# Last chunk of a layer emptied by ScalarE alone, batch-norm statistics aggregated per chunk pair, the loop over layers written out on all engines

## Chip, cores and metric

The kernel runs on one core of one Trainium2 chip. The time is the device time of one execution in microseconds (us); before the change the median of 3 runs is 1800.4 us (1799.3 to 1807.34).

## What is computed

A small vision tower on 64 images of 64 x 64. First a Fourier operator with four layers, then, on its output, layer norm and a linear attention block, then layer norm and a mixture of 8 experts. The change touches the four Fourier layers only. Each layer adds a product in the frequency domain (24 x 12 modes) and a product over channels, and then normalizes each of the 32 channels over all images and pixels:

```python
for i in range(L):                                   # L = 4
    x1 = _fourier_layer(v, W1, W2)                   # rfft2, 24 x 12 modes mixed over channels, irfft2
    x2 = jnp.einsum('bcxy,cd->bdxy', v, w_w[i]) + w_b[i][None, :, None, None]
    v = x1 + x2
    mean = jnp.mean(v, axis=(0, 2, 3), keepdims=True)
    var = jnp.var(v, axis=(0, 2, 3), keepdims=True)
    v = (v - mean) * jax.lax.rsqrt(var + BN_EPS)
    v = v * bn_g[i][None, :, None, None] + bn_b[i][None, :, None, None]
    if i < L - 1:
        v = jax.nn.relu(v)
out = jnp.einsum('bcxy,cu->bxyu', v, q_w) + q_b
```

The mean and variance need the whole of v, so no image of the next layer can be transformed before the last one of this layer has been counted.

## The kernel before

The images are worked on in 8 chunks of 8 images (`CHUNKS`), taken in 4 pairs (`PAIRS`). A chunk of v is 4.2 MB (128 partitions x 8192 fp32), so the field lives in DRAM (`u_scratch`) and passes through SBUF in quarters of 1.05 MB (`QUART`).

A layer has these stages. *Forward*: for each chunk ScalarE applies scale, shift and relu of the batch norm (`relu_forward`, L1031), TensorE transforms over x (`xd`, L698), VectorE turns the result (L1213), TensorE transforms over y (`yd`, L709), and both ScalarE and VectorE empty its banks. *Mix*: the product with the spectral weights (`mix`, L722). *Inverse*: for each chunk, GpSimd stages the spectrum (L1492), TensorE turns it (`back`, L737), transforms over x (`idftx`, L746) and over y together with the channel product (`out`, L760 and L765 or L770). While the `out` jobs of one chunk run, `back` and `idftx` of the next are interleaved; `inverse_jobs` gives the order, and `INV_LAST` is the last pair of a layer, whose second chunk has `out` jobs only. Layer 0 has a cheaper start (`FIELD`) in place of the forward stage.

The matmul results go to 8 PSUM banks. Job j of a segment uses bank j mod 8, and `owner` says which engine empties it: ScalarE the even ones, VectorE the odd ones (all `xd` are VectorE's). The engines run on counters: TensorE waits until `act_job` and `dve_job` say that a bank is empty, ScalarE and VectorE until `pe_job` says that it is full. The `out` banks go to SBUF with the bias added (L1005 on ScalarE, L1167 on VectorE).

VectorE also takes `bn_stats` of every 512 columns of v (L1179), 256 in a layer, each some jobs after the emptying (`statistics`). At the end of a layer, `batch_norm` waits for all, makes one `bn_aggr` over 768 columns (L1245), sends mean and variance through TensorE (L788, L790: a product with `avg`, which averages over the four partition groups of a channel), ScalarE takes the square root (L1059), and a dozen steps on one column lead to scale and shift (`sc`, `scf`; L1272 is the last). `sc_ready` then releases ScalarE's relu.

All transfers of v are issued by SyncE and GpSimd, each in its own fixed order. SyncE, in the inverse stage, stores a finished quarter (`store`, L482) and refills the buffer (`refill`, L472) once its bn_stats are counted and the store has landed. At the start of a loop pass it stores the last pair's chunks and loads the first two of the forward stage (`forward_loads`, L393). SyncE loads partitions 0 to 63 of a chunk there, GpSimd partitions 64 to 127. The loads of chunk 2 and on wait for the last store of the layer (`v_out[1]`) and for the `xd` jobs that free their buffer.

The loop over layers: layer 0 is written out (`m is None`), layers 1 to 3 are the three passes of a hardware loop, `Fori(0, LAYERS - 1)`, on each of the five engines, with counts and addresses computed from the loop register. The last layer's end is followed by the read-out (L817, `a_ready`) and the tail. A wait that `stop_for` makes has a second instruction behind it, which counts on another semaphore (L351, L352).

Of the kernel before, what the change touches and what calls it, by code (L numbers as in the profile page):

```python
# [17 lines left out]
ALU = mybir.AluOpType  # L18
# [26 lines left out]
V_ACT = 2 * 4 * CHUNKS  # L45
BN_STEPS = 16
BN_EPS = 1e-5
# [70 lines left out]
def owner(seg, j):  # L118
    return 1 if seg[j][0] == "xd" else j % 2

# [64 lines left out]
def build(nc, x_f, x_t, c_pos, p_t, p_e, w_bd, w_b, spec_w, bn_g, bn_b, q_bd, q_b, wqkv, wout, wgate, w1t, w2t, b1, bg, b2,  # L185
          c_fx, c_fyt, c_g, c_gy, c_gi, c_fyi, c_id, c_avg, c_ones, c_image, c_pick, c_row, out):
    ctx = ExitStack()
    with ctx:
# [35 lines left out]
        stats = sb("stats", CHUNKS * 16 * 6)  # L224
        bnw = sb("bnw", 16)
        wb_now = sb("wb_now", 1)
        sc = sb("sc", 2)
# [216 lines left out]
        def _(sp):  # L444
# [14 lines left out]
            def weights(m):  # L459
                cols = GS * M * 2 * C  # L460
                src = spec_w[:, 0:cols] if m is None else spec_w[:, bass.ds(m * cols + cols, cols)]
                sp.dma_start(w_mix, src).then_inc(w_in, 16)
# [61 lines left out]

            with sp.Fori(0, LAYERS - 1) as m:

                before = Counts(*(m * n + z for n, z in zip(N_LAYER, inv_pair(None, PAIRS - 1))))
                for q in range(4):
                    store(INV_LAST, before, PAIRS - 1, 0, q)

                def first():
                    sp.dma_start(gx[:, :], c_g[bass.ds(m, 1)].rearrange("a p n -> (a p) n")).then_inc(g_in, 16)
                    store(INV_LAST, before, PAIRS - 1, 1, 0)

                def second():
                    for q in range(1, 4):
                        store(INV_LAST, before, PAIRS - 1, 1, q)

                def third():
                    for dst, src in ((wconv[:, :], w_bd[bass.ds(m + 1, 1)]), (gi[0:96, :], c_gi[bass.ds(m + 1, 1)])):  # L540
                        sp.dma_start(dst, src.rearrange("a p n -> (a p) n")).then_inc(wc_in, 16)
# [70 lines left out]
        def _(pe):  # L612
# [161 lines left out]
            def inverse(m):  # L774
                run(MIX, at_mix(m), m)
                run(INV_FIRST, at_inv(m), m)
                a, d = done_after(inv_pair(m, 0), INV_PAIR, -1)
                stop_for(pe, "pe", act_job, a)
                stop_for(pe, "pe", dve_job, d)
                for i in range(PAIRS - 1):  # L780
                    run(INV_PAIR, inv_pair(m, i), m, i)
                run(INV_LAST, inv_pair(m, PAIRS - 1), m, PAIRS - 1)

                a, d = done_after(plus(at_inv(m), N_INV), INV_LAST, -1)
                pe.wait_ge(act_job, a)
                pe.wait_ge(dve_job, d)
                pe.wait_ge(bn_agg, layer(m) + 1)
                pe.matmul(bank[7][:, 0:1], avg[:, :], bnw[:, 0:1], start=True, stop=True).then_inc(bn_mm, 1)  # L788
                pe.wait_ge(bn_dev, layer(m) + 1)
                pe.matmul(bank[7][:, 8:9], avg[:, :], bnw[:, 2:3], start=True, stop=True).then_inc(bn_mm, 1)  # L790
                pe.wait_ge(bn_diag, layer(m) + 1)
                pe.matmul(bank[7][:, 16:48], pick_c[:, :], sc_diag[:, :], start=True, stop=True).then_inc(bn_mm, 1)
                stop_for(pe, "pe", sc_ready, layer(m) + 1)

            run(FIELD, Counts(0, 0, 0), None)
            inverse(None)
            with pe.Fori(0, LAYERS - 1) as m:
                pe.wait_ge(g_in, m * 16 + 16)
# [198 lines left out]
        def _(act):  # L997
# [69 lines left out]
            inverse(None)  # L1067
            with act.Fori(0, LAYERS - 1) as m:
                act.wait_ge(sc_ready, m + 1)
# [81 lines left out]
        def _(dve):  # L1151
# [28 lines left out]

            def statistics(seg, base, i, job):

                kind, c = job[0], job[1]
                at_end = seg is INV_LAST and c == 1
                if kind == "out" and job[3] == 3:
                    g = job[2]
                    if at_end and g == 0:
                        for bq in (3, 2):
                            stat(seg, base, i, 0, 3, bq)
                    for bq in (1, 0, 3, 2) if at_end else (1, 0) if g == 3 else ():  # L1190
                        stat(seg, base, i, c, g, bq)
                elif seg is not INV_FIRST and kind == "back" and job[2:] == (BQ - 1, 1):
# [3 lines left out]
                    elif i > 0:  # L1196
                        for bq in (3, 2):
                            stat(INV_PAIR, earlier(base), i - 1, 1, 3, bq)
                    for bq in (1, 0, 3, 2):
                        stat(seg, base, i, c - 1, 0, bq)  # L1200
                elif seg is not INV_FIRST and kind == "idftx" and job[2] in (3, 7):
                    for bq in (1, 0, 3, 2):
                        stat(seg, base, i, c - 1, job[2] // 4 + 1, bq)

            def earlier(base):
# [8 lines left out]

            def run(seg, base, i=0):

                for j, job in enumerate(seg):
# [9 lines left out]
                    if job[0] in ("out", "back", "idftx"):  # L1227
                        statistics(seg, base, i, job)

            def batch_norm(m, wait_at):  # L1230
# [10 lines left out]
                def column(k):  # L1241
                    return chan[:, k:k + 1] if m is None else chan[:, bass.ds(m + (k + 1), 1)]

                stop_for(dve, "dve", stat_done, n * (16 * CHUNKS) + 16 * CHUNKS)
                step(dve.bn_aggr(bnw[:, 0:2], stats[:, :]))  # L1245
                dve.sem_inc(bn_agg, 1)
                dve.wait_ge(bn_mm, n * 3 + 1)
                step(dve.tensor_copy(bnw[:, 5:6], bank[7][:, 0:1]))
                step(dve.tensor_tensor(bnw[:, 6:7], bnw[:, 0:1], bnw[:, 5:6], ALU.subtract))
                step(dve.scalar_tensor_tensor(out=bnw[:, 2:3], in0=bnw[:, 6:7], scalar=bnw[:, 6:7],  # L1250
                                              in1=bnw[:, 1:2], op0=ALU.mult, op1=ALU.add))
                dve.sem_inc(bn_dev, 1)
                dve.wait_ge(bn_mm, n * 3 + 2)
                step(dve.tensor_scalar(bnw[:, 3:4], bank[7][:, 8:9], BN_EPS, None, ALU.add))
                dve.sem_inc(bn_var, 1)
# [20 lines left out]
            def inverse(m):  # L1276
                run(MIX, at_mix(m))
                run(INV_FIRST, at_inv(m))
                for i in range(PAIRS - 1):
                    run(INV_PAIR, inv_pair(m, i), i)  # L1280
                run(INV_LAST, inv_pair(m, PAIRS - 1), PAIRS - 1)

            dve.sem_inc(dve_job, 4)
            dve.wait_ge(const_in, CONST_READY)
            link(dve.tensor_copy(wb_now[:, 0:1], chan[:, 0:1]))
# [200 lines left out]
        def _(pool):  # L1486
# [40 lines left out]
def _constants():  # L1527
# [146 lines left out]
```

## Time and profile before

| | |
|---|---|
| median of 3 runs | 1800.4 us |
| profiled execution | 1805.84 us, span 1804.0 us, 55653 instructions |
| TensorE busy (matmul) | 1482.3 us, 82% |
| VectorE | 1094.3 us, 61% |
| ScalarE | 962.9 us, 53% |
| GpSimd | 115.2 us, 6% |
| DMA, 16 engines | 398.95 MB, queue of SyncE 57.9%, queue of GpSimd 11.1% |
| mean granted TensorE clock | 0.86 |

Busy time is summed over stages, each of which has another limit. By the page's 40 slices of 45.1 us, TensorE is at 8 or 9 tenths through the inverse stages, and the DMA engines stand at 9 tenths from the end of one inverse stage to the end of the next forward stage. A layer takes some 385 us: 100 to 120 forward, 50 mix, 190 inverse. In the page and the answers a name such as area_x<-bank is the tensor written and the tensor read; area_v and area_x are the two v buffers of the inverse stage, area_o and area_v those of the forward stage.

### The profile page before, as it was taken

Reading aid. Unit: us, or ns where it says so; the run is one execution under the profiler, and the core shown is the slowest. Engines: PE = TensorE matmul, PEld = TensorE weight load, DVE = VectorE, ACT = ScalarE, POOL = GpSimd, SP = SyncE. Lnnn points to the kernel's source line nnn. Section 1 sums busy time; section 2 is a strip of 40 time slices with the busy share of each in tenths; the row PEclk is TensorE's granted clock in tenths of the full one; section 3 lists DMA queues with packets and bytes.
Section 4 is the critical chain, followed back from the end, with each engine's and each line's share of the span. In section 5 each row is a group of like instructions: output and inputs, shape, how many; then the busy total and the mean of one; then the engine's idle time right before and its main releaser. Section 6 shows DMA issues by size and latency. Waiting matters only on the chain.

```text
span 1804.0 us, 55653 instructions
## 1 busy us (share of the span) xinstructions
PE 1482.3 (82%) x23398; PEld 1096.1 (61%) x23398; DVE 1094.3 (61%) x1716; ACT 962.9 (53%) x1460; POOL 115.2 (6%) x143
## 2 busy tenths in 40 slices
PE   6889995788799884788899856887999862686998
PEld 6778882556578762556787732666777610665444
DVE  1358887464388785563588765543788831753555
ACT  1334334684477655872676637854777511322565
POOL 0010100110000000100101001100000003000000
PEclk9889997698699995897899976985999976685999
DMA  3026689996289999992599999972799966100551
GB/s 134 3 75 237 212 309 264 251 257 212 96 299 365 318 329 277 260 283 87 202 344 342 353 283 267 272 245 97 262 342 350 370 219 186 44 1 30 166 169 35
DMA packets 170157, 398.95 MB, mean 221 GB/s; under 512 B 22768, under 2 KB 25328, under 8 KB 156848
## 3 DMA queue, kind: packets, MB, share of 16 engines
q1 hardware_dynamic: 162224, 344.99, 57.9%
q0 software_dynamic: 7680, 50.34, 11.1%
q8 instruction: 190, 3.11, 0.7%
q14 instruction: 63, 0.52, 0.1%
HBM read 267.23 MB, written 128.06 MB: 219 GB/s over the span
## 4 chain that ended last, share of the span: by engine, by line
PE 57%; DMA 21%; DVE 6%; issue 6%; ACT 5%; SPq 4%; DVEq 0%; ACTq 0%
PE bank L746 10%; PE bank L760 10%; PE bank L709 7%; DMA area_o<-u_scratch 6%; PE bank L722 5%; DMA area_v<-u_scratch 5%; DMA u_scratch<-area_v 5%; PE bank L737 4%; DMA u_scratch<-area_x 4%; PE bank L770 3%; PE bank L918 3%; PE bank L941 3%; SPq L436 2%; PE bank L765 2%; PE bank L698 2%
## 5 line engine op out<-in xcount | busy, mean ns | idle before, releaser
L746 PEld LDWEIGHTS bank<-gi,area_pt 96*64 96x64 f32 x4096 | 225.8, 138 | 56.2 <-issue 48.7
L746 PE MATMUL bank<-gi,area_pt 96*64 96x128 f32 x4096 | 240.6, 276 | 8.6 <-ACT area_pt L999 7.8
L1161 DVE COPY area_x<-bank 128x288 f32<-128x288 f32 (+1 forms) x128 | 73.2, 572 | 203.9 <-PE bank L709 142.6
L1031 ACT ACTIVATE area_o<-area_o,scf 128x512 f32<-128x512 f32 x192 | 139.0, 805 | 56.4 <-DMA area_o<-u_scratch 39.6
L1179 DVE BATCH_NORM_STATS2 stats<-area_v 128x6 f32<-128x512 f32 x256 | 159.1, 677 | 7.5 <-ACT area_v L1005 7.5
L1179 DVE BATCH_NORM_STATS2 stats<-area_x 128x6 f32<-128x512 f32 x256 | 158.8, 677 | 4.2 <-ACT area_x L1005 4.2
L1031 ACT ACTIVATE area_v<-area_v,scf 128x512 f32<-128x512 f32 x192 | 139.7, 806 | 23.8 <-DMA area_v<-u_scratch 23.8
L1161 DVE COPY area_pt<-bank 96x384 f32<-96x384 f32 (+1 forms) x192 | 107.6, 594 | 71.1 <-PE bank L746 55.1
L1005 ACT ACTIVATE area_v<-bank,wb_now 128x512 f32<-128x512 f32 x128 | 80.9, 683 | 113.9 <-PE bank L770 65.4
L760 PEld LDWEIGHTS bank<-fyi,area_x 64*128 64x128 f32 x2048 | 120.7, 189 | 31.4 <-issue 20.4
L760 PE MATMUL bank<-fyi,area_pt 64*128 64x128 f32 x2048 | 131.5, 278 | 5.1 <-DVE area_pt L1161 5.1
L1005 ACT ACTIVATE area_x<-bank,wb_now 128x512 f32<-128x512 f32 x128 | 80.9, 683 | 102.1 <-PE bank L770 60.3
L760 PE MATMUL bank<-fyi,area_x 64*128 64x128 f32 x2048 | 132.9, 280 | 1.7 <-DVE area_x L1167 1.1
L760 PEld LDWEIGHTS bank<-fyi,area_pt 64*128 64x128 f32 x2048 | 119.3, 188 | 24.4 <-issue 14.7
L722 PE MATMUL bank<-area_x,area_s 32*32 32x128 f32 x4608 | 97.1, 392 | 37.3 <-issue 31.0
L1213 DVE STREAM_TRANSPOSE area_pt<-bank 128x512 f32<-128x512 f32 x96 | 91.7, 1059 | 53.6 <-PE bank L698 53.5
L698 PE MATMUL bank<-area_o,gx 64*32 64x512 f32 x768 | 68.5, 779 | 56.6 <-ACT area_o L1031 32.8
L1464 DVE TENSOR_TENSOR area_pt<-area_pt,area_x 128x1024 f32<-128x1024 f32 x64 | 75.7, 1225 | 63.3 <-ACT area_pt L1143 51.5
L1038 ACT ACTIVATE area_v<-area_v,sc 128x2048 f32<-128x2048 f32 x48 | 100.3, 2089 | 25.9 <-DMA area_v<-u_scratch 25.9
L1038 ACT ACTIVATE area_x<-area_x,sc 128x2048 f32<-128x2048 f32 x48 | 100.5, 2094 | 17.8 <-DMA area_x<-u_scratch 17.6
L722 PEld LDWEIGHTS bank<-area_x,area_s 32*32 32x32 f32 x4608 | 73.1, 130 | 60.2 <-issue 54.0
L709 PEld LDWEIGHTS bank<-fyt,area_o 64*128 64x128 f32 x1536 | 97.1, 205 | 18.6 <-DVE area_pt L1213 14.4
(191 smaller groups left out, 2309.0 us busy)
## 6 DMA issues: line engine op xcount, KB each, us to landing
u_scratch<-area_v SPq DMA_DIRECT2D x60, 1024.0 KB, 8.9
u_scratch<-area_x SPq DMA_DIRECT2D x60, 1024.0 KB, 9.9
area_v<-u_scratch SPq DMA_DIRECT2D x53, 1024.0 KB, 8.8
area_x<-u_scratch SPq DMA_DIRECT2D x53, 1024.0 KB, 8.1
area_o<-u_scratch POOLq DMA_DIRECT2D x48, 512.0 KB, 16.4
area_o<-u_scratch SPq DMA_DIRECT2D x48, 512.0 KB, 22.2
area_v<-u_scratch POOLq DMA_DIRECT2D x48, 512.0 KB, 18.9
area_v<-u_scratch SPq DMA_DIRECT2D x48, 512.0 KB, 21.5
```

The lines of the kernel that those rows point to most:

```text
L698: mm = pe.matmul(four[oh][bq * 32:(bq + 1) * 32, :], gx[rows, bq * 32:(bq + 1) * 32], src[:, 4 * r:4 * r + 4, bq], start=True, stop=True)
L709: mm = pe.matmul(four[2 * h + e][:, k * 96:(k + 1) * 96], spec[c % 2][rows, src:src + P], fyt[rows, part * 96:(part + 1) * 96], start=(par ...
L722: mm = pe.matmul(four[k][t * C:(t + 1) * C, kyg * P:(kyg + 1) * P], w_mix[rows, at:at + C], xs[rows, x_at:x_at + P], start=(ri == 0), stop ...
L746: mm = pe.matmul(ps[cols, k * P:(k + 1) * P], src[:, 4 * n + k, cols], gi[0:96, h * P:(h + 1) * P], start=True, stop=True)
L760: pe.matmul(to, pix_inv[c][rows, at:at + P], fyi[rows, :], start=(n == 0 and e == 0), stop=False)
L1005: return act.activation(dst, src, ACT.Identity, bias=wb_now[:, 0:1])
L1031: done = act.activation(at, at, ACT.Relu, bias=scf[:, 16 + o:17 + o], scale=scf[:, o:o + 1])
L1038: act.activation(at, at, ACT.Relu, bias=sc[:, 1:2], scale=sc[:, 0:1]).then_inc(v_act, 1)
L1161: return dve.tensor_copy(dst, src)
L1179: dve.bn_stats(stats[:, cols], outs(c, g, bq)).then_inc(stat_done, 1)
L1213: return dve.transpose(dst, src)
L1464: dve.tensor_tensor(hid, hid, cb[:, at:at + 512].unsqueeze(1).to_broadcast([P, 2, 512]), ALU.mult)\
```

## The change

Three parts, on one kernel.

1. `owner` gives all 16 `out` jobs of the last chunk of a layer to ScalarE. VectorE then has only their `bn_stats`, in the order of the banks.
2. `bn_aggr` runs once per chunk pair over 192 columns into `parts` (mean and variance of four pairs, and a ninth column that holds 4 x epsilon). Three of the four run inside the inverse stage, on VectorE between the last `bn_stats` of a pair and the first of the next; the fourth at the end. The means are averaged over partition groups and pairs by TensorE and a reduce; squared deviations, variances and epsilon are summed by a second product and a second reduce. There is one chained step less.
3. `Fori` over layers becomes a Python loop on TensorE, ScalarE, VectorE, GpSimd and SyncE, so that layers 1 to 3 stand in the code three times, with constants where registers were.

```diff
-BN_STEPS = 16
+BN_STEPS = 15
@@ owner
-    return 1 if seg[j][0] == "xd" else j % 2
+    if seg[j][0] == "xd":
+        return 1
+    return 0 if seg is INV_LAST and seg[j][0:2] == ("out", 1) else j % 2
@@ sync
-            with sp.Fori(0, LAYERS - 1) as m:
+            for m in range(LAYERS - 1):
...
@@ tensor
-                pe.wait_ge(bn_agg, layer(m) + 1)
-                pe.matmul(bank[7][:, 0:1], avg[:, :], bnw[:, 0:1], start=True, stop=True).then_inc(bn_mm, 1)
+                pe.wait_ge(bn_agg, layer(m) * PAIRS + PAIRS)
+                pe.matmul(bank[7][:, 0:2 * PAIRS], avg[:, :], parts[:, 0:2 * PAIRS], start=True, stop=True).then_inc(bn_mm, 1)
                 pe.wait_ge(bn_dev, layer(m) + 1)
-                pe.matmul(bank[7][:, 8:9], avg[:, :], bnw[:, 2:3], start=True, stop=True).then_inc(bn_mm, 1)
+                pe.matmul(bank[7][:, 16:16 + 2 * PAIRS + 1], avg[:, :], parts[:, :], start=True, stop=True).then_inc(bn_mm, 1)
...
-            with pe.Fori(0, LAYERS - 1) as m:
+            for m in range(LAYERS - 1):
@@ scalar
-            with act.Fori(0, LAYERS - 1) as m:
+            for m in range(LAYERS - 1):
@@ vector, statistics
-                    for bq in (1, 0, 3, 2) if at_end else (1, 0) if g == 3 else ():
+                    for bq in range(4) if at_end else (1, 0) if g == 3 else ():
...
                     elif i > 0:
                         for bq in (3, 2):
                             stat(INV_PAIR, earlier(base), i - 1, 1, 3, bq)
+                        aggregate(n, i - 1)
...
+            def aggregate(n, i):
+
+                stop_for(dve, "dve", stat_done, n * (16 * CHUNKS) + (i + 1) * 32)
+                dve.bn_aggr(parts[:, 2 * i:2 * i + 2], stats[:, i * 192:(i + 1) * 192]).then_inc(bn_agg, 1)
@@ vector, batch_norm
-                stop_for(dve, "dve", stat_done, n * (16 * CHUNKS) + 16 * CHUNKS)
-                step(dve.bn_aggr(bnw[:, 0:2], stats[:, :]))
-                dve.sem_inc(bn_agg, 1)
+                mean = parts[:, 0:2 * PAIRS].rearrange("p (i a) -> p a i", a=2)[:, 0]
+                aggregate(n, PAIRS - 1)
                 dve.wait_ge(bn_mm, n * 3 + 1)
-                step(dve.tensor_copy(bnw[:, 5:6], bank[7][:, 0:1]))
-                step(dve.tensor_tensor(bnw[:, 6:7], bnw[:, 0:1], bnw[:, 5:6], ALU.subtract))
-                step(dve.scalar_tensor_tensor(out=bnw[:, 2:3], in0=bnw[:, 6:7], scalar=bnw[:, 6:7],
-                                              in1=bnw[:, 1:2], op0=ALU.mult, op1=ALU.add))
+                step(dve.tensor_reduce(bnw[:, 5:6], bank[7][:, 0:2 * PAIRS].rearrange("p (i a) -> p a i", a=2)[:, 0], AX.X, ALU.add))
+                step(dve.tensor_scalar(mean, mean, bnw[:, 5:6], None, ALU.subtract))
+                step(dve.tensor_tensor(mean, mean, mean, ALU.mult))
                 dve.sem_inc(bn_dev, 1)
                 dve.wait_ge(bn_mm, n * 3 + 2)
-                step(dve.tensor_scalar(bnw[:, 3:4], bank[7][:, 8:9], BN_EPS, None, ALU.add))
+                step(dve.tensor_reduce(bnw[:, 3:4], bank[7][:, 16:16 + 2 * PAIRS + 1], AX.X, ALU.add))
...
-            with dve.Fori(0, LAYERS - 1) as m:
+            for m in range(LAYERS - 1):
@@ gpsimd
-            with pool.Fori(0, LAYERS - 1) as m:
+            for m in range(LAYERS - 1):
@@ constants
-    avg = np.kron(np.ones((XQ, XQ)), np.eye(C)) / XQ
+    avg = np.kron(np.ones((XQ, XQ)), np.eye(C)) / (XQ * PAIRS)
```

## Rows read from the trace of the kernel before

**Rows 1.** The page, part 4: shares of the chain that ended last, by engine.
```profile
PE 57%; DMA 21%; DVE 6%; issue 6%; ACT 5%; SPq 4%; DVEq 0%; ACTq 0%
```

**Rows 2.** Timeline at layer 1's end: start us, duration us, instructions [idle before, releaser].
```profile
664.40 1.26 ACT L1005 ACTIVATE area_x<-bank,wb_now 128x512 f32<-128x512 f32 x2 [1.79 <-PE bank L770]
...
669.75 1.14 PE L770 MATMUL bank<-area_x,wconv 32*32 32x512 f32 x32
...
671.08 1.26 ACT L1005 ACTIVATE area_x<-bank,wb_now 128x512 f32<-128x512 f32 x2 [2.14 <-PE bank L770]
...
674.92 2.46 DVE L1179 BATCH_NORM_STATS2 stats<-area_x 128x6 f32<-128x512 f32 x4
677.53 3.62 DVE L1245 BATCH_NORM_AGGREGATE bnw<-stats 128x2 f32<-128x768 f32 x1
...
686.66 0.19 DVE L1272 COPY scf<-bank 128x32 f32<-128x32 f32 x1 [0.40 <-PE bank L792]
```

**Rows 3.** Windows of 5 us behind layer 0's end; last columns: PEclk, DMA share, GB/s.
```profile
305.00:310.00 5.00, 3.58 (x32) 0.26 (x16) 2.44 (x3) 5.00 (x8) 0.00 (x0) 0.50 1.09 361
...
355.00:360.00 5.00, 5.00 (x76) 5.00 (x76) 0.00 (x0) 3.93 (x7) 0.00 (x0) 0.79 1.01 270
```

**Rows 4.** Timeline, forward stage of layer 1: chunk 2's loads by SyncE, ScalarE's waits.
```profile
309.75 5.94 SPq L393 DMA_DIRECT2D area_o<-u_scratch  x4
...
333.51 2.93 ACT L1031 ACTIVATE area_o<-area_o,scf 128x512 f32<-128x512 f32 x4 [9.24 <-DMA area_o<-u_scratch]
...
337.48 2.93 ACT L1031 ACTIVATE area_o<-area_o,scf 128x512 f32<-128x512 f32 x4 [1.05 <-DMA area_o<-u_scratch]
```

**Rows 5.** DMA queues from 275 to 285 us: packets, MB, share of 16 engines.
```profile
q1 hardware_dynamic: 739, 2.52, 100.0%
```

**Rows 6.** Chain of waits between layers 1 and 2: start us, us, what.
```profile
680.73 18.57 DMA u_scratch<-area_x
...
700.81 28.71 DMA area_o<-u_scratch
```

**Rows 7.** Timeline within an inverse pair of layer 1: VectorE's copies, TensorE's next group.
```profile
548.12 1.39 DVE L1167 TENSOR_SCALAR area_v<-bank,wb_now 128x512 f32<-128x512 f32 x2
...
550.56 1.86 PEld L760 LDWEIGHTS bank<-fyi,area_pt 64*128 64x128 f32 x32 [0.17 <-ACT area_x L1038]
```

**Rows 8.** Timeline of SyncE at the first jump back, and at the loop's exit.
```profile
643.72 5.43 SPq L472 DMA_DIRECT2D area_x<-u_scratch  x2
654.55 5.60 SPq L482 DMA_DIRECT2D u_scratch<-area_v  x4
...
1409.03 6.39 SPq L472 DMA_DIRECT2D area_x<-u_scratch  x2
1415.89 10.61 SPq L556 DMA_DIRECT2D area_o<-u_scratch  x6
```

**Rows 9.** Timeline: ScalarE's first relu after the batch norm, layers 0 and 1.
```profile
301.59 11.39 ACT L1031 ACTIVATE area_o<-area_o,scf 128x512 f32<-128x512 f32 x16 [3.24 <-DVEq L1273]
...
689.93 11.39 ACT L1031 ACTIVATE area_o<-area_o,scf 128x512 f32<-128x512 f32 x16 [6.25 <-issue]
```

**Rows 10.** The page, part 3: one of the two instruction queues.
```profile
q8 instruction: 190, 3.11, 0.7%
```

**Rows 11.** Timeline of GpSimd in the inverse stage of layer 1.
```profile
588.64 1.63 POOL L1492 COPY area_s<-area_o 128x1728 f32<-128x1728 f32 x1 [20.64 <-PE bank L737]
```

**Rows 12.** Windows of 5 us at the two jumps back (columns as in rows 3).
```profile
650.00:655.00 5.00, 5.00 (x104) 3.87 (x102) 3.56 (x6) 3.41 (x4) 0.00 (x0) 1.00 0.66 228
655.00:660.00 5.00, 5.00 (x98) 3.93 (x96) 4.78 (x8) 4.05 (x5) 0.00 (x0) 1.00 0.93 341
...
1035.00:1040.00 5.00, 5.00 (x101) 3.87 (x99) 4.48 (x7) 3.43 (x6) 0.00 (x0) 1.00 0.71 227
1040.00:1045.00 5.00, 5.00 (x102) 3.87 (x99) 3.63 (x6) 4.76 (x4) 0.00 (x0) 1.00 0.57 212
```

**Rows 13.** Chain of waits behind the last layer.
```profile
1454.59 8.75 PE bank L817 x56
```

More of the change, by code:

```diff
@@ L225, in build @@
         bnw = sb("bnw", 16)
+        parts = sb("parts", 2 * PAIRS + 1)
         wb_now = sb("wb_now", 1)
@@ L460, in weights @@
                 cols = GS * M * 2 * C
-                src = spec_w[:, 0:cols] if m is None else spec_w[:, bass.ds(m * cols + cols, cols)]
+                src = spec_w[:, layer(m) * cols:(layer(m) + 1) * cols]
                 sp.dma_start(w_mix, src).then_inc(w_in, 16)
@@ L531, in first @@
                 def first():
-                    sp.dma_start(gx[:, :], c_g[bass.ds(m, 1)].rearrange("a p n -> (a p) n")).then_inc(g_in, 16)
+                    sp.dma_start(gx[:, :], c_g[m]).then_inc(g_in, 16)
                     store(INV_LAST, before, PAIRS - 1, 1, 0)
@@ L539, in third @@
                 def third():
-                    for dst, src in ((wconv[:, :], w_bd[bass.ds(m + 1, 1)]), (gi[0:96, :], c_gi[bass.ds(m + 1, 1)])):
-                        sp.dma_start(dst, src.rearrange("a p n -> (a p) n")).then_inc(wc_in, 16)
+                    for dst, src in ((wconv[:, :], w_bd[m + 1]), (gi[0:96, :], c_gi[m + 1])):
+                        sp.dma_start(dst, src).then_inc(wc_in, 16)
                 forward_loads(sp, "sp", m, 0, (first, second, third))
@@ L1179, in stat, with statistics @@
                 dve.bn_stats(stats[:, cols], outs(c, g, bq)).then_inc(stat_done, 1)
-            def statistics(seg, base, i, job):
+            def statistics(n, seg, base, i, job):
                 kind, c = job[0], job[1]
@@ L1213, in turn, with run @@
                 return dve.transpose(dst, src)
-            def run(seg, base, i=0):
+            def run(seg, base, i=0, n=None):
                 for j, job in enumerate(seg):
@@ L1227, in run @@
                     if job[0] in ("out", "back", "idftx"):
-                        statistics(seg, base, i, job)
+                        statistics(n, seg, base, i, job)
             def batch_norm(m, wait_at):
@@ L1241, in column @@
                 def column(k):
-                    return chan[:, k:k + 1] if m is None else chan[:, bass.ds(m + (k + 1), 1)]
-                stop_for(dve, "dve", stat_done, n * (16 * CHUNKS) + 16 * CHUNKS)
-                step(dve.bn_aggr(bnw[:, 0:2], stats[:, :]))
-                dve.sem_inc(bn_agg, 1)
+                    return chan[:, n + k:n + k + 1]
+                mean = parts[:, 0:2 * PAIRS].rearrange("p (i a) -> p a i", a=2)[:, 0]
+                aggregate(n, PAIRS - 1)
                 dve.wait_ge(bn_mm, n * 3 + 1)
-                step(dve.tensor_copy(bnw[:, 5:6], bank[7][:, 0:1]))
-                step(dve.tensor_tensor(bnw[:, 6:7], bnw[:, 0:1], bnw[:, 5:6], ALU.subtract))
-                step(dve.scalar_tensor_tensor(out=bnw[:, 2:3], in0=bnw[:, 6:7], scalar=bnw[:, 6:7],
-                                              in1=bnw[:, 1:2], op0=ALU.mult, op1=ALU.add))
+                step(dve.tensor_reduce(bnw[:, 5:6], bank[7][:, 0:2 * PAIRS].rearrange("p (i a) -> p a i", a=2)[:, 0], AX.X, ALU.add))
+                step(dve.tensor_scalar(mean, mean, bnw[:, 5:6], None, ALU.subtract))
+                step(dve.tensor_tensor(mean, mean, mean, ALU.mult))
                 dve.sem_inc(bn_dev, 1)
                 dve.wait_ge(bn_mm, n * 3 + 2)
-                step(dve.tensor_scalar(bnw[:, 3:4], bank[7][:, 8:9], BN_EPS, None, ALU.add))
+                step(dve.tensor_reduce(bnw[:, 3:4], bank[7][:, 16:16 + 2 * PAIRS + 1], AX.X, ALU.add))
                 dve.sem_inc(bn_var, 1)
@@ L1279, in inverse @@
                 for i in range(PAIRS - 1):
-                    run(INV_PAIR, inv_pair(m, i), i)
-                run(INV_LAST, inv_pair(m, PAIRS - 1), PAIRS - 1)
+                    run(INV_PAIR, inv_pair(m, i), i, layer(m))
+                run(INV_LAST, inv_pair(m, PAIRS - 1), PAIRS - 1, layer(m))
             dve.sem_inc(dve_job, 4)
+            link(dve.memset(parts[:, 2 * PAIRS:2 * PAIRS + 1], PAIRS * BN_EPS))
             dve.wait_ge(const_in, CONST_READY)
```

## The prediction, made before the changed kernel ran

> **What bounds the kernel now.** I read the page's chain first [rows 1]: TensorE has just over half of it and transfers to and from u_scratch a fifth, so the limit changes from stage to stage, and the change must be priced at each of the four layer ends. The order of time there is: last output groups on TensorE, their emptying, bn_stats, one bn_aggr, a chain of small steps, then ScalarE's relu of chunk 0 and the forward x transform.
>
> The timeline of such an end, layer 1's, shows what is late [rows 2]. TensorE's last group ends at 669.75+1.14 = 670.89. VectorE, which empties two banks and takes four bn_stats per group, ends its statistics at 674.92+2.46 = 677.38 and the aggregate at 677.53+3.62 = 681.15; the last small step ends at 686.85. ScalarE empties its two banks of a group in 1.26 us and then idles 1.79 us, so it has room for the other two.
>
> Then I looked at what the next stage waits for. In stretches of 5 us the DMA share is about 1.0 in all 17 from 275 us (end of layer 0) to 360, and after the ends of layers 1 and 2 likewise; two of the 17 rows stand for them [rows 3]. In the steady forward stage the rate is some 270 GB/s. The loads of a chunk (8 x 512 KB) are issued from 309.75 on, ScalarE gets the first quarter at 333.51, 24 us later, and the next 4 us behind, each time after a wait for DMA [rows 4]. Their rate is 252 GB/s also where SyncE's queue has the engines alone, 2.52 MB in 10 us at 100% [rows 5], so this is work that the 16 engines have to do, not a gap between requests. The chain runs over the last chunk's store (18.57 us to landing) and the load behind it (28.71 us), not over the batch norm [rows 6]. So from the first three layer ends on, the DMA engines set the time up to the end of the forward stage; behind the last layer there is no forward stage, and the chain goes straight from bn_aggr into the read-out.
>
> **The change part by part.**
>
> *(a) ScalarE empties the last chunk alone.* Two banks take 1.26 us, so four take 2.5, against 1.79+1.26 = 3.05 us that TensorE needs per group [rows 2]. At that pace ScalarE would begin the last group at 664.40+2x3.05 = 670.5; it begins at 671.08, since TensorE waits for banks that VectorE empties late: 0.6 us that go. New: TensorE ends at 670.3, ScalarE at 673.0, VectorE's last bn_stats (2.46/4 = 0.6) at 673.7 instead of 677.4. Saved 3.7 us. VectorE needs 2.46 us per group then, and keeps up. SyncE's stores of this chunk wait for the emptying: the first group's is ready 1.2 us later than now (two more banks), the last's some 2 us earlier; both lie in a stretch in which the DMA engines have a backlog, so I cost both at 0.
>
> *(b) Aggregate per pair.* The 768-column bn_aggr takes 3.62 us. No row shows one of 192 columns; the bounds are 0.19 us (a small step) and 3.62. I take a fixed 0.19 plus a quarter of the rest: 1.05 us. Saved at the end: 2.6 us. Of the small steps, copy, subtract, multiply-add and the add of epsilon become reduce, subtract, multiply and reduce over at most nine columns, and the two products get 8 and 9 columns instead of 1. The step over 32 columns still takes 0.19 us, so I cost this at 0, within 0.2 either way. (a) and (b) together: **6.3 us per layer end**.
>
> Three aggregates per layer move into the inverse stage, on VectorE between two old and four new bn_stats. Each adds 1.05 plus about 0.15 us for the wait on its own statistics and 0.1 of issue, some 1.3 us. Queued behind are the four bn_stats and then VectorE's share of the next output group, copies that end at 548.12+1.39 = 549.51 and whose banks TensorE needs at 550.56 [rows 7]: a cover of 1.05 us. So TensorE is 0.25 us late each time. In layers 1 and 2 the stretch behind is held by DMA anyway; in layers 0 and 3 I count 3 x 0.25 each, **1.5 us lost**. With no cover it would be 12 x 1.3 = 16 us.
>
> *(c) Loops written out.* At the two jumps back, SyncE is late: in layer 1 it ends its last refill at 643.72+5.43 = 649.15 and issues the next store, whose data are ready, at 654.55, 5.4 us later. At the exit of the loop, after layer 3, the same gap is 1415.89 - 1415.42 = 0.5 us [rows 8]. ScalarE likewise: before its first relu it idles 3.24 us at the loop's entry, released by the batch norm, and 6.25 us at the first jump, by "issue" [rows 9]. So a jump costs SyncE 4.9 us and ScalarE 3.0; unrolled, both go, and if the gaps aren't the jump's, nothing goes. The Trainium skill (Runtime: NRT & Kernel Launch, Instruction fetch mechanics) says that prefetch is sequential and a taken branch outside the window must fetch its target first; by that rule the gaps go in full, and the sum is the one below.
>
> The code is fetched anew on each pass already: its larger queue moved 3.11 MB [rows 10] for the page's 55653 executed instructions, 56 bytes each. Written-out code therefore doesn't raise that traffic, and waits against registers become waits against constants. GpSimd waits 20.64 us for TensorE from one of its 1.63 us copies to the next; of this row there are four alike, two in layer 0 (no registers) and two in layer 1 [rows 11]. A chunk takes 22.3 us in both, so constants gain 0 in the bulk; bounds 0 and 1 us per layer.
>
> **What of it reaches the end.** Layer 0's end: 6.3 us earlier, but no DMA stretch is idle, and chunk 2's loads wait for the last chunk's store, not for the batch norm. Worth 0. Layer 1's end: 6.3 + 3.0 us on ScalarE, worth 0 for the same reason; SyncE's 4.9 us, however, meet idle DMA engines: shares 0.66 and 0.93 of 5 us are 1.7 + 0.35 = **2.0 us** of idle time, which the stores can fill [rows 12]. Layer 2's end: 0.71 and 0.57 are 3.6 us idle; but a group comes only every 3.05 us, while its 1.05 MB would go out in 2.9 (at the 361 GB/s of [rows 3]); over four groups some 0.5 us stay: **3.1 us**. Layer 3's end: the whole **6.3 us**, for the read-out at 1454.59 follows the small steps directly, and its first two chunks lie on chip [rows 13].
>
> Sum: 2.0 + 3.1 + 6.3 - 1.5 = **9.9 us**. The profiled execution (1805.84 us, span 1804.0) would become 1795.9. It lies 5.4 us above the median of 1800.4, and the three runs spread over 8 us, since how long the inverse stages stall on DMA differs; against the median I get **1790**.
>
> **The rivals.**
>
> *All ends count.* If the forward stage were held by the delay from request to data rather than by the engines' work, an earlier release would shift everything. Then 4 x 6.3 + 2 x 3.0 - 1.5 = 30 us, **1770**; half of it 1780. For it: some 270 GB/s there, against 361 in one of the stretches of [rows 3]. Against it: a share of 1.0, and quarters that arrive 4 us apart though they were issued 2 us apart. The Trainium skill (DMA: Bandwidth & Descriptors, Specifications) puts the HBM limit of a core at about 358 GB/s; by it the forward stage would have a quarter to spare, which is this rival's case; the 361 of that stretch agrees with the figure within 1%. 18%.
>
> *Only the tail counts.* SyncE starts its stores earlier and then waits for TensorE's later groups, the DMA engines are idle a little later instead, and the cover of the aggregates is used up: 6.3 minus 0 to 3, **1796**. 25%. In it also the case that the gaps at the jumps are not the jump's, and stay.
>
> *Slower: a 192-column aggregate costs what a 768-column one does.* Then each of the twelve takes 3.6 us amid the inverse stage, 2.8 us beyond the cover (3.62 + 0.25 - 1.05 [rows 7]). Layers 0 and 3, where TensorE sets the pace, give 17 us, the other two up to 17 more; the ends save only 3.7. 1800.4 + 17 to 34 - 3.7 - 5.1 is 1809 to 1826, say **1815**. It decides from a duration of about 1.6 us on, where 12 losses of 0.8 us eat the gain. Against it: 3.62 us are nineteen times a small step, so most of it must go with the columns. 5%.
>
> **How the numbers follow.** Forecast 52%, all ends 18%, tail only 25%, slower 5%. Predicted 1790. Half a percent, 9 us, is about what a measurement of this kernel can tell from no change, and the forecast lies only just beyond it: of its 52 I give 36 to faster and 16 to the same. With all ends 54% faster (18 of 18), with tail only 25 + 16 = 41% the same, 5% slower. The range leaves out the slow case and the deeper half of "all ends", and takes in half a percent of scatter around tail only: 1775 to 1800.
>
> **What would show it.** Right: aggregates of about 1.0 us; statistics end some 3.4 us after TensorE's last group; SyncE's gap at layers 1 and 2 under 1 us; after the batch norm of layers 0 to 2, ScalarE or TensorE idle longer on area_v and area_o loads, with the forward stage's length from store to last load unchanged; the read-out 6 us closer behind the last layer's last group. Wrong: DMA shares clearly under 1.0 before and a forward stage that starts and ends 6 to 9 us earlier (all ends), a chunk period above 22.3 us in layer 0 (cover gone), or inverse stages of layers 1 and 2 whose DMA stalls change by more than 3 us, which I can't foresee.

## The result, and the profile after

| | before | changed |
|---|---|---|
| median, 12 runs each | 1801.3 us | 1793.2 us |
| lowest and highest | 1792.4, 1812.5 | 1783.6, 1811.8 |
| profiled execution (span) | 1805.84 (1804.0) | 1790.48 (1788.6) |

The ratio is 0.9944, with a 95% interval of 0.9916 to 0.9972: about 10 us faster, 5 to 15. A second set of runs gave 0.9961 (0.9931 to 0.9990). One run of the changed kernel in the first set, two in the second and one in the repeat of the delayed kernel below lie more than 1.5% above the fastest of their set, count as a slower state and are left out of the ratios; with them in, plain means give 0.9953, 0.9974 and 0.9947. The two profiled spans differ by 15.4 us, more than the runs do, so I compare stage lengths over several profiles below and not the spans.

The page of the changed kernel, parts 1 and 4, against the table and [rows 1]:

```profile
span 1788.6 us, 53058 instructions
...
PE 1475.6 (82%) x23398; PEld 1098.0 (61%) x23398; DVE 1072.7 (60%) x1697; ACT 979.3 (55%) x1492; POOL 115.2 (6%) x143
...
PE 63%; DMA 17%; ACT 6%; DVE 5%; issue 4%; SPq 4%; DVEq 0%; ACTq 0%; POOLq 0%
```

ScalarE has 32 instructions more, the eight banks in each of four layers that VectorE gave up. In all there are 2595 instructions fewer: registers and loop control that the constants replace.

The timeline at layer 1's end in the changed kernel (start us, duration us, instructions, idle before), which answers to [rows 2] and [rows 9]:

```profile
655.67 2.42 ACT L1008 ACTIVATE area_x<-bank,wb_now 128x512 f32<-128x512 f32 x4 [0.64 <-PE bank L773]
...
660.46 1.14 PE L773 MATMUL bank<-area_x,wconv 32*32 32x512 f32 x32
...
661.78 2.42 ACT L1008 ACTIVATE area_x<-bank,wb_now 128x512 f32<-128x512 f32 x4 [0.64 <-PE bank L773]
662.61 2.47 DVE L1182 BATCH_NORM_STATS2 stats<-area_x 128x6 f32<-128x512 f32 x4 [0.58 <-ACT area_x L1008]
665.23 1.02 DVE L1212 BATCH_NORM_AGGREGATE parts<-stats 128x2 f32<-128x192 f32 x1
...
671.65 0.19 DVE L1279 COPY scf<-bank 128x32 f32<-128x32 f32 x1 [0.56 <-PE bank L795]
671.93 11.39 ACT L1034 ACTIVATE area_o<-area_o,scf 128x512 f32<-128x512 f32 x16 [3.10 <-DVEq L1280]
...
689.41 8.57 ACT L1034 ACTIVATE area_v<-area_v,scf 128x512 f32<-128x512 f32 x12 [6.09 <-DMA area_v<-u_scratch]
```

ScalarE empties four banks in 2.42 us of the 3.05 us that a group takes, VectorE's statistics follow 0.8 us behind, and end 3.5 us after TensorE's last output, where it was 6.5 (677.38 - 670.89). From there to the last small step it takes 6.8 us where it was 9.5. ScalarE's relu starts 0.1 us after that step, not 3 us. And then, on chunk 1, it waits 6.09 us for DMA. Before the change it waited 0.50 us there:

```profile
701.82 8.57 ACT L1031 ACTIVATE area_v<-area_v,scf 128x512 f32<-128x512 f32 x12 [0.50 <-DMA area_v<-u_scratch]
```

Counted from TensorE's last output, chunk 0's relu starts 8.7 us sooner than before (10.3 us instead of 19.0), chunk 1's only 3.1 us sooner (27.8 instead of 30.9). The difference, 5.6 us, is this longer wait; most of the gain of this layer end went there.

SyncE at the same place, in answer to [rows 8]:

```profile
639.75 0.36 SPq L475 DMA_DIRECT2D area_x<-u_scratch  x1
640.29 11.13 SPq L485 DMA_DIRECT2D u_scratch<-area_v  x4
```

The gap between the last refill and the first store is 640.29 - 640.11 = 0.2 us, where it was 5.4. But the four stores behind it are now issued over 11.1 us, where it was 5.6 [rows 8]: SyncE waits for TensorE's groups between them. The last is out 10.2 us ahead of TensorE's last output, before the change 10.7 us ahead of it, so only the first ones go sooner.

The last layer's end, TensorE's last output group and the start of the read-out, first before the change (its read-out starts at 1454.59 [rows 13]), then changed:

```profile
1435.60 1.14 PE L770 MATMUL bank<-area_x,wconv 32*32 32x512 f32 x32
```

```profile
1426.78 1.14 PE L773 MATMUL bank<-area_x,wconv 32*32 32x512 f32 x32
...
1439.80 5.23 PE L820 MATMUL bank<-area_v,a 128*32 128x512 f32 x32 [0.31 <-DVEq L1354]
```

The read-out starts 17.9 us behind the last output before, and 11.9 us behind it in the changed kernel: 6.0 us sooner.

### The profile page after: what moved, and what is told of

It is laid out like the page before. It is cut to its first block, busy times and chain, and to the rows that moved or that the text cites. A ratio compares the mean times of both kernels' runs of the same rounds, so it can differ in the third digit from the quotient of the medians.

```text
span 1788.6 us, 53058 instructions
## 1 busy us (share of the span) xinstructions
PE 1475.6 (82%) x23398; PEld 1098.0 (61%) x23398; DVE 1072.7 (60%) x1697; ACT 979.3 (55%) x1492; POOL 115.2 (6%) x143
## 3 DMA queue, kind: packets, MB, share of 16 engines
q0 software_dynamic: 7680, 50.34, 11.1%
## 4 chain that ended last, share of the span: by engine, by line
PE 63%; DMA 17%; ACT 6%; DVE 5%; issue 4%; SPq 4%; DVEq 0%; ACTq 0%; POOLq 0%
PE bank L763 12%; PE bank L749 11%; PE bank L712 8%; PE bank L725 6%; DMA area_o<-u_scratch 5%; PE bank L773 5%; PE bank L740 4%; DMA u_scratch<-area_x 4%; DMA area_v<-u_scratch 4%; PE bank L921 3%; PE bank L944 3%; DMA u_scratch<-area_v 3%; PE bank L768 2%; SPq L439 2%; PE bank L692 2%
## 5 line engine op out<-in xcount | busy, mean ns | idle before, releaser
L1008 ACT ACTIVATE area_x<-bank,wb_now 128x512 f32<-128x512 f32 x160 | 99.3, 684 | 89.9 <-PE bank L773 51.9
L1002 ACT ACTIVATE area_x<-bank 128x288 f32<-128x288 f32 (+1 forms) x128 | 62.3, 508 | 101.8 <-PE bank L712 72.4
L712 PEld LDWEIGHTS bank<-fyt,area_o 64*128 64x128 f32 x1536 | 101.7, 213 | 25.2 <-issue 14.4
L712 PE MATMUL bank<-fyt,area_o 64*128 64x96 f32 x1536 | 104.6, 299 | 13.8 <-issue 11.6
## 6 DMA issues: line engine op xcount, KB each, us to landing
area_o<-u_scratch POOLq DMA_DIRECT2D x48, 512.0 KB, 16.5
area_o<-u_scratch SPq DMA_DIRECT2D x48, 512.0 KB, 20.9
```

The lines of the kernel that those rows point to most:

```text
L712: mm = pe.matmul(four[2 * h + e][:, k * 96:(k + 1) * 96], spec[c % 2][rows, src:src + P], fyt[rows, part * 96:(part + 1) * 96], start=(par ...
L1008: return act.activation(dst, src, ACT.Identity, bias=wb_now[:, 0:1])
```

## The experiments

In each ratio the runs of the kernel before beside it are the base. "Changed" is the kernel after the whole change, at 0.9944 and 0.9961.

**The loops alone.** The kernel before, with the five `Fori` replaced as in the change and nothing else:

```diff
-            with sp.Fori(0, LAYERS - 1) as m:
+            for m in range(LAYERS - 1):
...
```

> The kernel before with its loops over layers written out, and nothing else (part c alone). Theory of the prediction: SyncE's 5 us gap between its last refill and the next store at the ends of layers 1 and 2 shrinks to 0.5 us, ScalarE's relu follows the batch norm within 0.3 us; the DMA engines are idle 2.0 and 3.1 us less. 5 us faster than before (ratio 0.997). Rival, all ends count: 5 + 2 x 3 = 11 us faster (0.994). Rival, gaps are not the jump's: no change, and the gaps stay.

Measured: 1.0001 (0.9980 to 1.0021), no difference. The gap at SyncE is gone all the same (last refill issued at 642.59+0.36 = 642.95, store at 643.13), and ScalarE's relu follows the batch norm at once. So the jumps did cost what the gaps say, and no gain in time can be seen from taking them out, within 4 us either way. In 26 windows of 1 us each, from some 33 to 7 us ahead of the last output, the DMA engines' missing share adds up to 2.4 us before the change and 1.2 here at layer 1's end, 3.7 and 1.8 at layer 2's. Instead of 5.1 us of idle time, 3.1 came back.

**Everything but the loops.** The changed kernel with its five loops as hardware loops again.

```diff
-            for m in range(LAYERS - 1):
+            with sp.Fori(0, LAYERS - 1) as m:
...
```

> The changed kernel with its loops over layers as hardware loops again (parts a and b without c). Theory: only the last layer's end counts, 6.3 - 1.5 = 5 us faster than before (ratio 0.997). Rival, all ends count: 4 x 6.3 - 1.5 = 24 us faster (0.987). The trace of the changed kernel shows 8 us less between the end of layer 0 and the mix of layer 1, where the theory had 0; if that is the batch norm's 6.3 us coming through, it is here too, and the ratio is about 0.993.

Measured: 0.9964 (0.9933 to 0.9995), 6.5 us faster, 1 to 12. The theory's 5 us lie inside, the rival's 24 don't.

**A later batch norm at the first three layer ends, and at the last.** The condition is `n < 3` in one kernel and `n == 3` in the other:

```diff
...
+                if n < 3:
+                    stop_for(dve, "dve", stat_done, (n + 1) * 16 * CHUNKS)
+                    for k in range(2):
+                        delayed[0] += 1
+                        dve.bn_aggr(bnw[:, 8:10], stats[:, :]).then_inc(late, 1)
+                        dve.wait_ge(late, delayed[0])
                 aggregate(n, PAIRS - 1)
```

> The changed kernel with two more bn_aggr of 768 columns ahead of the last aggregate, at the ends of layers 0, 1 and 2 only: 2 x 3.7 = 7.4 us each, 22 us in all. Theory (forward stages are held by the DMA engines' work): costs 0 to 3 us against the changed kernel, ratio to before 0.994 to 0.996. Rival, all ends count: 22 us, ratio 1.006. Part-way, if only layer 0's end counts: 7 us, 0.998.

> The same two more bn_aggr, 7.4 us, at the end of the last layer only. Theory and rival agree that this end counts in full: 7.4 us slower than the changed kernel, ratio to before 0.998. If it costs clearly less, then the read-out is held by something else, and the 6.3 us of the prediction are wrong.

Measured: 0.9980 (0.9951 to 1.0008) for the first three, 1.0001 (0.9977 to 1.0025) for the last. Against the mean of the changed kernel's two ratios, 7.45 us of delay at the last end cost about 0.5%, 9 us give or take 5: all of it. In its trace the read-out starts 19.4 us behind the last output, 7.5 us later than in the changed kernel. The three other ends together got 22 us and cost 0.2 to 0.4%. That left it open whether one of them, layer 0's, lets something through, so I ran it again with the other kernels of the table below.

> Once more the changed kernel with two more bn_aggr (7.4 us) at the ends of layers 0 to 2, for a second profile: the stretch from TensorE's last output of layer 0 to the mix's end of layer 1 was 194.7 us in the first, against 185.2, 187.4, 187.8 and 190.5 in four kernels with a short layer end. If layer 0's end lets the batch norm through, it is 191 us or more again, and the ratio 0.998 to 1.000; if that was scatter, it is 185 to 190, and the ratio 0.994 to 0.997.

Measured: 0.9933 (0.9910 to 0.9957), the same as the changed kernel without delay. The two together say 0.996: 22 us of delay cost nothing that can be seen, and by the intervals at most some 5 us.

The stage lengths in the profiles say the same. From TensorE's last output of a layer to the end of the next layer's mix (GpSimd's first copy), in us:

| profile | layer end lasts | 0 to 1 | 1 to 2 | 2 to 3 |
|---|---|---|---|---|
| before | 15.9 | 193.2 | 190.7 | 191.8 |
| loops alone | 15.9 | 188.6 | 192.0 | 187.6 |
| changed | 10.2 | 185.2 | 189.7 | 197.1 |
| changed, second profile | 10.2 | 187.4 | 195.0 | 193.3 |
| all but the loops | 10.2 | 190.5 | 189.7 | 192.0 |
| delay at the last end only | 10.2 | 187.8 | 191.3 | 191.4 |
| delay at the first three | 17.6 | 194.7 | 189.7 | 188.6 |
| the same, second profile | 17.6 | 189.1 | 194.7 | 197.2 |
| six bn_aggr at the first three | 32.2 | 195.3 | 200.4 | 199.8 |
| half loads | 10.1 | 162.0 | 167.4 | 165.2 |
| half loads, delay | 17.6 | 168.4 | 175.9 | 172.7 |

"Layer end lasts" is from the last output to the last small step. With full loads the stretch is 185 to 197 us whether the batch norm takes 10, 16 or 18 us of it. Its scatter between profiles of like kernels is some 5 us, as large as what the change saves.

**A long delay.** Six `bn_aggr` in place of two.

> As the kernel with two more bn_aggr at the ends of layers 0 to 2, but with six: 6 x 3.7 = 22 us each, 66 us in all. Theory: chunk 2's loads are issued once chunk 7's store has landed and the first x transform is done; in the changed kernel the transform is done some 10 us before the landing, so 10 us of a delay cost nothing and the rest stalls the issue of loads; queued loads of chunk 1 hide some more. 3 x 7 to 12 = 21 to 36 us slower than the changed kernel, ratio 1.006 to 1.014. Rival, all ends count: 66 us, ratio 1.031.

Measured: 1.0062 (1.0030 to 1.0094), 20 us slower than the changed kernel at 66 us of delay, just under the 21 to 36 expected. The slack is larger than the 10 us I had taken: (66 - 20) / 3, some 15 us per layer end; beyond it the delay counts, as its row in the table shows (195 to 200 us).

**The changed kernel again**, for a second profile and ratio:

> The changed kernel once more, for its stage lengths in a second profile and a ratio beside the kernels of this call. Every theory expects the ratio of before, 0.994 within 0.003. The stretch from TensorE's last output of layer 0 to the mix's end of layer 1, 193.2 us before and 185.2 in the changed kernel's first profile, is open: if it is scatter, this profile may have anything from 185 to 194; if it is the batch norm coming through, it has 185 to 188.

Measured: 0.9961 (0.9931 to 0.9990), and 187.4 us in the stretch between layers 0 and 1.

**Half of the forward loads.** This leaves out the second half of each quarter that the forward stage loads; the arithmetic runs on what lay there.

```diff
-                eng.dma_start(v_fwd[p][oh * S:(oh + 1) * S, q * QUART:(q + 1) * QUART], src[:, at:at + QUART])\
+                eng.dma_start(v_fwd[p][oh * S:(oh + 1) * S, q * QUART:q * QUART + QUART // 2], src[:, at:at + QUART // 2])\
```

> The changed kernel with each load of the forward stage cut to its first half: 50 MB less of transfer in three layers, the other half of each quarter is what lay there before. The arithmetic is unchanged in amount, its values are not. Theory (the DMA engines' work holds the forward stage): 50 MB at 250 to 270 GB/s are 185 to 200 us of DMA time less; the forward stages then hang on ScalarE's relu (64 of 0.8 us for 8 chunks, two engines after it) and TensorE, and get 25 to 45 us shorter each: 75 to 130 us faster, ratio 0.93 to 0.96. Rival (delay, not work): under 30 us.

> Half loads as in the kernel before this one, and two more bn_aggr at the ends of layers 0 to 2 (7.4 us each, 22 in all). Theory: with the DMA engines no longer the limit of the forward stage, the batch norm's length counts at these ends: 15 to 22 us slower than half loads alone, where it cost some 6 with full loads. If it costs under 6 again, it is not the DMA work that hides it.

Measured: 0.9499 (0.9472 to 0.9526) without and 0.9608 (0.9581 to 0.9635) with the two added `bn_aggr`. With the DMA engines relieved, the same 22 us of delay cost 0.0109 x 1801 = 19.6 us, give or take 7, and 6.4, 8.5 and 7.5 us in the three stretches of the table. The window in the forward stage of layer 1 with half loads, then the same stage in the changed kernel (last columns: granted clock, DMA share, GB/s):

```profile
340.00:360.00 20.00, 17.32 (x306) 12.50 (x292) 15.93 (x20) 19.86 (x32) 4.10 (x8) 1.00 0.76 188
```

```profile
340.00:350.00 10.00, 5.92 (x64) 3.12 (x58) 7.22 (x8) 9.66 (x18) 2.04 (x4) 0.70 1.02 248
...
400.00:410.00 10.00, 8.69 (x141) 6.46 (x139) 6.23 (x7) 8.07 (x13) 0.00 (x0) 1.00 1.03 287
```

ScalarE is busy for 19.86 of 20 us there: the relu is the next limit, and the batch norm that releases it is then on the path. With full loads the DMA share stays above 1.0. ScalarE is nearly full in some windows there too (9.66 of 10 us in the first row), but in 80 of the 100 us from 310 to 410 in all, against 87 of the 90 us from 300 to 390 with half loads.

**More aggregates inside the inverse stage.** `aggregate` repeats its `bn_aggr` twice more for the first three pairs of each layer:

```diff
...
+                for k in range(2 if i < PAIRS - 1 else 0):
+                    delayed[0] += 1
+                    dve.bn_aggr(bnw[:, 8:10], stats[:, i * 192:(i + 1) * 192]).then_inc(late, 1)
+                    dve.wait_ge(late, delayed[0])
                 dve.bn_aggr(parts[:, 2 * i:2 * i + 2], stats[:, i * 192:(i + 1) * 192]).then_inc(bn_agg, 1)
```

> The changed kernel with each of the twelve aggregates inside the inverse stages taken three times instead of once (two more of 1.02 us plus some 0.1 us of waiting each). Theory: one aggregate fits under TensorE's work (the trace of the changed kernel shows 0.06 us lost per pair in layer 0 where the prediction had 0.25), three do not: about 2.2 us more of VectorE time per place, cover used up, 1.5 to 2.2 us later each in layers 0 and 3, less in 1 and 2 where DMA holds: 9 to 26 us slower than the changed kernel. In layer 0 the stretch between GpSimd's copies grows from 22.3 to some 24 us at three places. Rival, there is room for more: under 4 us.

Measured: 1.0084 (1.0054 to 1.0115), 22 to 25 us slower than the changed kernel. GpSimd's timeline shows the price of the first place in layer 0, first the changed kernel, then this one; the copy lies behind the aggregates:

```profile
187.78 1.63 POOL L1500 COPY area_s<-area_o 128x1728 f32<-128x1728 f32 x1 [20.70 <-PE bank L740]
```

```profile
189.31 1.63 POOL L1506 COPY area_s<-area_o 128x1728 f32<-128x1728 f32 x1 [22.81 <-PE bank L741]
```

The wait for TensorE is 20.64 us before the change [rows 11], 20.70 with one aggregate and 22.81 with three. One fits (0.06 us lost), the next two cost 2.11 us. VectorE's next copy begins 4.15 us behind TensorE's group before the change, 5.27 us with one aggregate and 7.38 with three. So one adds 1.12 us of work and three add 3.23; less what is lost, 0.06 and 2.17 us, both leave a cover of 1.06 us, just about used up by one aggregate.

The other two places of layer 0 cost more, 3.8 and 3.5 us. VectorE's copy is as late there, but TensorE's group behind the wait takes longer. The same group behind the third place, changed kernel, then this one:

```profile
261.16 2.06 PE L763 MATMUL bank<-fyi,area_pt 64*128 64x128 f32 x32
```

```profile
268.54 3.44 PE L764 MATMUL bank<-fyi,area_pt 64*128 64x128 f32 x32 [2.10 <-issue]
```

In this trace the granted clock is 0.5 (1.2 GHz of 2.4) for 3.4 us there, and for 3.4 us behind the second place. Both times TensorE had just waited 2.1 us; behind the first place it waited as long, and the clock stayed at 1.0. So at two of the three places the wait was followed by slower work, which cost up to 1.6 us more.

**Why the forward loads are slow.** Two more kernels. In the first SyncE issues both halves of each load and GpSimd none:

```diff
-                eng.dma_start(v_fwd[p][oh * S:(oh + 1) * S, q * QUART:(q + 1) * QUART], src[:, at:at + QUART])\
-                   .then_inc(f_in[oh][p][q], 16)
+                for k in range(2):
+                    at = k * COLS + q * QUART
+                    eng.dma_start(v_fwd[p][k * S:(k + 1) * S, q * QUART:(q + 1) * QUART], src[:, at:at + QUART])\
+                       .then_inc(f_in[k][p][q], 16)
...
-                forward_loads(pool, "pool", m, 1, (lambda: None,) * 3)
```

> The changed kernel with both halves of each forward load issued by SyncE, none by GpSimd (the same bytes and shapes on one queue). If the slow rate of the forward stage (about 265 GB/s) comes from two queues sharing the engines, it rises towards 400 and the forward stages get up to 35 us shorter each. If it belongs to the transfers themselves, as 252 GB/s where SyncE's half loads ran alone suggests, the rate stays within 10%, and the kernel changes by under 1%, either way: SyncE's loads of chunk 0 lose their head start of 60 us, which costs up to 8 us per layer at its end, but no longer press on the inverse stage before.

Measured: 1.0176 (1.0110 to 1.0242), some 2.2% slower than the changed kernel, where I had allowed for under 1%. The rate in its forward stage is 222 to 230 GB/s at a DMA share of 1.0. Two queues aren't the cause of the slow rate; one alone is slower.

In the second the loads keep their size, place and queue, but have the form of the inverse stage's:

```diff
-                eng.dma_start(v_fwd[p][oh * S:(oh + 1) * S, q * QUART:(q + 1) * QUART], src[:, at:at + QUART])\
+                rows = block_of(c)[4 * q + 2 * oh:4 * q + 2 * oh + 2].rearrange("n p w -> p n w")
+                at = q * QUART + oh * (QUART // 2)
+                eng.dma_start(v_fwd[p][:, at:at + QUART // 2].rearrange("p (n w) -> p n w", n=2), rows)\
```

> The changed kernel with the forward stage's loads in the form of the inverse stage's: the same 512 KB per transfer, on the same queues, at the same places in the order, but onto 128 partitions in pieces of 2 KB instead of onto 64 partitions in pieces of 8 KB. The data then lie in the wrong order, so this changes what is computed; the amount of work is the same. If the form of the transfer sets the 265 GB/s of the forward stage, the rate rises to 350 to 400 and the forward stages get 25 to 45 us shorter each, ratio to before 0.93 to 0.97, as with half loads. If the rate is set by reads from u_scratch in this phase or by the two queues, it stays at 265 and the ratio at 0.995.

Measured: 0.9465 (0.9429 to 0.9501), 96 us faster than the kernel before and some 88 us faster than the changed one. Its windows in the forward stage of layer 1, and its DMA issues (count, KB each, us to landing):

```profile
300.00:310.00 10.00, 6.65 (x56) 1.04 (x64) 7.44 (x8) 10.00 (x15) 2.89 (x4) 0.50 1.05 371
...
340.00:350.00 10.00, 8.66 (x154) 5.75 (x150) 8.61 (x12) 9.85 (x17) 2.89 (x4) 1.00 0.86 302
```

```profile
area_o<-u_scratch POOLq DMA_DIRECT2D x48, 512.0 KB, 8.7
area_o<-u_scratch SPq DMA_DIRECT2D x48, 512.0 KB, 10.0
```

In the changed kernel the same two medians are 16.5 and 20.9 us. From 310 to 320 us this kernel reaches 387 GB/s at a share of 1.04. The rate over the share, some 350 to 370 GB/s here against 213 to 285 in the changed kernel, is what full engines move: in this form the same bytes need about seven tenths of the DMA time. Later the share falls below 1.0 and ScalarE is busy in nearly all of each window, so the rate of those windows isn't the engines' limit. This kernel reads the values in an order that the x transform can't use, so it shows what the form costs and is no finished version.

Two things changed in the form, the number of partitions and the size of the pieces. The other traces tell them apart. The half loads have pieces of 4 KB instead of 8, onto 64 partitions as before: their row above gives 188 / 0.76 = 247 GB/s at a full share, no better than the 243 and 279 of the two rows of full loads under it. And the load of the mix weights puts 2304 KB onto 128 partitions in pieces of 18 KB: it runs at 385 GB/s and a share of 0.98 (412 to 416 us in the changed kernel). So smaller pieces aren't what makes the other form fast. Fast were the loads onto 128 partitions, slow those onto 64; why that is so, no run here shows.

## Why the prediction was right, point by point

- **The size**: 1790 us and 10 us faster were forecast, 1793.2 and 5 to 15 us measured. The sum came out right, but partly by luck, since two of its terms missed in opposite directions. With 0 to 3.1 us for the jumps and 0.2 us for the aggregates it would be 6 to 9 us, which the measurement can't tell from 9.9. So the rival by which only the tail counts isn't excluded: everything but the loops gave 6.5 us, the loops alone nothing that can be seen, and its mechanism, a SyncE that starts its stores sooner and then waits for TensorE's groups, is in the trace.
- **The layer's end, 6.3 us**: statistics end 3.0 us sooner after the last output, the steps behind them are 2.7 us shorter, and the last output itself is no longer late by 0.6. That is 6.3 us; at the last layer's end, where it counts, the read-out follows the last output 6.0 us sooner. The 192-column aggregate takes 1.02 us; 1.05 was estimated.
- **0 at the first three ends**: shown, to within some 5 us of 22. 22 us of added delay cost nothing measurable, with half loads they cost 19.6, and the last end pays in full. The longer waits for DMA appear where they were expected. The 252 GB/s that I took for SyncE's loads alone [rows 5] holds a store as well; from 280 to 285 us, with loads alone, the rate is 208 GB/s at a share of 1.02. It is the same argument with a slower load. The rival by which all ends count, and with it its case that the forward stage has a quarter of the bandwidth to spare, falls: by the Trainium skill's limit of some 358 GB/s (DMA: Bandwidth & Descriptors, Specifications) 265 GB/s leaves room, and the kernel with the other form shows that there is room, at up to 387 GB/s; but not for transfers of this form, whose share is at 1.0 all the same. I wrote that 361 GB/s agree with that figure. They are near it, but other windows of the kernel before lie well above, at 398 to 409 GB/s, this one in the inverse stage among them; the measurement decides:

```profile
630.00:635.00 5.00, 5.00 (x100) 3.87 (x98) 3.77 (x7) 3.06 (x3) 0.00 (x0) 1.00 1.05 408
```

- **The jumps, 2.0 + 3.1 us: this step failed.** The gaps of 5 and 3 us were the jumps', as the Trainium skill has it (Runtime: NRT & Kernel Launch, Instruction fetch mechanics: "Branching breaks sequential prefetch"), and the trace agrees that the jump costs time: 5.4 us became 0.2, and at the loop's entry, with registers but no jump, SyncE's gap is 0.45 us. What the engine does in the gap isn't seen. But I took every idle microsecond of the DMA engines in a window as one that the stores would fill. In its place the runs show stores of which the last is out no sooner than before, 3.1 us of 5.1 filled, and no gain from the loops alone (0 with an interval of 4 us either way). Whether the 3.1 us reach the end is below what these runs can tell.
- **The aggregates, -1.5 us**: too dear. 0.06 us lost per place in layer 0, about 0.2 us in a layer. The cover of 1.05 us was right (1.06 by the experiment); the work was taken too large, 1.3 us per aggregate where it is 1.12, since the wait behind `bn_stats` and the issue take 0.1 us together and not 0.25. The mechanism of the slower rival is real: with 3 us of aggregates per place the kernel is 22 to 25 us slower than the changed one, and part of that is a lower clock, which no rival had.
- **No traffic more by written-out code**: 3.00 MB on the larger instruction queue, 3.11 before [rows 10].

What stays open: the runs of one kernel spread over 15 to 35 us, and the stretches of the table over some 10. Which transfer order makes one execution of a layer longer than another wasn't tried.

## What to carry to other kernels

A step that ends a stage is worth its length only where the next stage's first demand waits for it. Look at the DMA share behind it first: here a stage with a share of 1.0 absorbed up to some 15 us of delay per layer end, and gave nothing back when the end got 6 us shorter: of four identical savings one counted. When such a stage holds the kernel, price its transfers by form, here the number of partitions, and not by bytes alone: the same bytes in another form were worth some 88 us more, ten times this change.

## What the runs showed of the hardware that I had not expected

- Loads of 512 KB onto 64 partitions in 8 KB pieces run at 215 to 288 GB/s from two queues (10 us windows of the changed kernel, 310 to 410 us) and at 222 to 230 GB/s from one, with the DMA share at 1.0. Onto 128 partitions in 2 KB pieces they reach 387 GB/s at a share of 1.04; the weights, onto 128 partitions in 18 KB pieces, 385 at 0.98. Pieces of 4 KB onto 64 partitions are no faster than those of 8 KB (247 GB/s at a full share).
- `bn_aggr` takes 1.02 us for 192 columns and 3.62 for 768; on a line through these two, 0.15 us fixed and 4.5 ns per column.
- The jump back of the hardware loop delays SyncE by 5 to 6 us and ScalarE by 3 to 5 (its relu starts 3.1 and 3.9 us behind the last small step at the two jumps before the change, 4.9 with the hardware loops put back into the changed kernel, 0.1 without a loop). GpSimd, whose copy and next load stand on either side of the jump, isn't delayed at all (0.7 us both with and without it).
- A wait of 2.1 us on TensorE, busy before and after, was followed by 3.4 us at a granted clock of 0.5 at two of three places in layer 0, and by none at the third; the group of 2.06 us took 3.69 and 3.44.
